# Low-rank product B y on four column strips in plain float32, once per batch

## The chip, the cores and the metric

The kernel runs on one core of a Trainium2 chip. The metric is the time of one execution in microseconds on the device. The engines are TensorE (PE in the rows; PEld is its weight load), VectorE (DVE), ScalarE (ACT), GpSimd (POOL) and SyncE (SP), which issues all transfers here. They run side by side, each in the order of its own program, and wait for each other by semaphores.

## What is computed

For each of 8 batches an adapter number picks a weight W (2048 x 2048) and a pair A (2048 x 16), B (16 x 2048). With x of 512 tokens by 2048 features:

```python
x = x + einsum('bsi,boi->bso', x, W[ids])       # y = x + x W^T
Bx = einsum('bni,bri->bnr', x, B[ids])          # here x is y
out = x + einsum('bnr,bor->bno', Bx, A[ids])    # y + (y B^T) A^T
```

Everything is float32. W is 16 MB and is loaded anew for each batch.

## The kernel before

Features lie on the 128 partitions and tokens on the columns, so x, y and the output are 16 tiles of 128 x 512. A **row** of the program is one batch; it has 8 **steps** S (p = 0 to 7 in the row), and each step makes two tiles of W x (`t` = 0, 1) out of 16 chunks `k` of the contraction, in 4 blocks `c` of 4 chunks.

Float32 values are split: `copy` on ACT rounds a tensor to the type float32r (`x_hi`, `w_hi`), `sub` on DVE makes the rest (`x_lo`, `w_lo`). Per chunk and tile TensorE then runs three matmuls, w_hi x_hi, w_hi x_lo and w_lo x_hi: 96 per step. The blocks' weights come through four buffers: `split_w` for a block waits until TensorE is through with that block of the step before (`blocks_done`), ACT copies, DVE subtracts, SP loads the next into the raw buffer.

At the end of a step DVE adds x to both tiles (`finish_y`, `y_ready`). x is not kept: POOL restores it into `y` as x_hi + x_lo (`y_restored`).

B y is spread over the steps. ACT copies the two new tiles to `y_hi`, DVE makes `y_lo`; ACT and DVE also split two chunks of B into `b_parts` (128 columns: four times 16 columns of the high part beside 16 of the low part). In the next step, ahead of chunk 6 (`BX_AT`), TensorE's `times_b` runs four matmuls of full width into the bank `bx`. After the last of a batch, in step p = 0 of the next row, ACT's `split_t` copies `bx` to `t_parts`, and DVE subtracts in two of its four groups of 32 partitions (rounded part and rest). Ahead of chunk 11 (`A_AT`) of every step `times_a` multiplies by two tiles of A (split into `a_parts`), and DVE's `add_out` writes the output tiles of the batch before.

The order on each engine is that of the code. On ACT in step p = 0: y_hi, split_w block 3, split_x, split_w block 0, b_parts, a_parts, split_w block 1, split_t, split_w block 2. DVE follows in the same order with the subtractions. After the last step a tail runs: finish_y, y_hi, y_lo, four matmuls of B, t_parts, then 16 matmuls by A, each into its own bank, with sums on DVE, ACT and POOL and 8 stores.

Of the kernel before, what the change touches and what calls it, by code (L numbers as in the profile page):

```python
# [37 lines left out]
BX_AT, A_AT = 6, 11  # L38


def low_rank_chain(nc, ids, xT, wT, bT, aT, outT):
# [4 lines left out]
    with ctx:  # L46
# [15 lines left out]
        y_hi, y_lo = sb("y_hi", 2 * TOKENS, f32r), sb("y_lo", 2 * TOKENS, f32r)  # L62
        b_raw = sb("b_raw", CHUNKS * RANK, f32)
        a_raw = sb("a_raw", FEAT, f32)
        b_parts = [sb(f"b_parts{i}", 2 * P, f32r) for i in range(2)]
# [5 lines left out]
        bx = ps("bx")  # L71
# [10 lines left out]
        y_hi_ready, y_lo_ready = sem("y_hi_ready"), sem("y_lo_ready")  # L82
        b_hi_ready, b_ready = sem("b_hi_ready"), sem("b_ready")
        a_hi_ready, a_ready = sem("a_hi_ready"), sem("a_ready")
        bx_done, ta_done = sem("bx_done"), sem("ta_done")
# [43 lines left out]
        def _(sp):  # L129
# [14 lines left out]
            def load_b(b, who):  # L144
                if not isinstance(b, int) or b > 0:
                    sp.wait_ge(b_ready, b * PAIRS)
                sp.dma_start(b_raw[:, :], bT[bass.ds(who, 1), :, :].rearrange("a p n -> p (a n)")).then_inc(b_loaded, 16)
# [14 lines left out]
            def step(b, p, u, prev, more, this, after):  # L162


                S = b * PAIRS + p
                late = isinstance(p, int) and p >= PAIRS - 2
                last = isinstance(p, int) and p == PAIRS - 1
                if not last or more:
                    load_w(S * BLOCKS + 7, 3, 0 if last else p + 1, after if last else this)
                if not late or more:  # L170
                    load_w(S * BLOCKS + 8, 0, p - (PAIRS - 2) if late else p + 2, after if late else this)
                    if last:
                        load_x(b + 1, 2)
                    load_w(S * BLOCKS + 9, 1, p - (PAIRS - 2) if late else p + 2, after if late else this)
                    if last:
                        load_x(b + 1, 3)
                if last:
                    load_a(b, this, prev)
                    if more:
                        load_b(b + 1, after)  # L180
                if prev:
                    store(b - 1, p, u)
                if not late or more:
                    load_w(S * BLOCKS + 10, 2, p - (PAIRS - 2) if late else p + 2, after if late else this)
                if late and not last and more:
                    load_x(b + 1, 0)
                    load_x(b + 1, 1)
# [19 lines left out]
            load_b(0, first)  # L207
# [15 lines left out]
        def _(act):  # L223
# [17 lines left out]
            def step(b, p, u, prev, more):  # L241
                S = b * PAIRS + p
                start = isinstance(S, int) and S == 0
                first = isinstance(p, int) and p == 0
                last = isinstance(p, int) and p == PAIRS - 1
                if not start:
                    if not isinstance(S, int) or S > 1:
                        act.wait_ge(bx_done, S - 1)
                    for t in range(2):
                        act.wait_ge(y_ready, S * 2 - 1 + t)  # L250

                        tile = TILES - 2 + t if first else p * 2 - 2 + t
                        copy(y_hi[:, t * TOKENS:(t + 1) * TOKENS], y[:, tok(tile)]).then_inc(y_hi_ready, 1)
                if not start:
                    split_w(S * BLOCKS + 3, 3, S)
                if first and not start:
                    split_x(b, 3)
                if not last or more:
                    split_w(S * BLOCKS + 4, 0, S + 1)
                    if last:  # L260
                        split_x(b + 1, 0)

                if first:
                    act.wait_ge(b_loaded, b * 16 + 16)
                if not isinstance(S, int) or S > 1:
                    act.wait_ge(bx_done, S - 1)
                copy(b_parts[u][:, :].rearrange("p (k c h r) -> p k c h r", k=2, c=REP, h=2)[:, :, :, 0, :],
                     b_raw[:, bass.ds(p * 2 * RANK, 2 * RANK)].rearrange("p (k c r) -> p k c r", k=2, c=1)
                     .to_broadcast([P, 2, REP, RANK])).then_inc(b_hi_ready, 1)


                if prev:
                    if first:
                        act.wait_ge(a_loaded, b * (16 * P // RANK))
                    copy(a_parts[u][:, :], a_raw[:, bass.ds(p * 2 * P, 2 * P)]).then_inc(a_hi_ready, 1)
                if not last or more:
                    split_w(S * BLOCKS + 5, 1, S + 1)
                    if last:
                        split_x(b + 1, 1)
                if prev and first:  # L280
                    split_t(b, S)
                if not last or more:
                    split_w(S * BLOCKS + 6, 2, S + 1)
                    if last:
                        split_x(b + 1, 2)

            def split_t(b, S):

                act.wait_ge(bx_done, S)
                copy(t_parts[:, :], bx[:, :]).then_inc(t_hi_ready, 1)  # L290
# [22 lines left out]
            act.wait_ge(bx_done, S - 1)  # L313
            for t in range(2):
                act.wait_ge(y_ready, S * 2 - 1 + t)
                copy(y_hi[:, t * TOKENS:(t + 1) * TOKENS], y[:, tok(TILES - 2 + t)]).then_inc(y_hi_ready, 1)
            split_t(BATCH, S)
# [5 lines left out]
        def _(pool):  # L323
# [15 lines left out]

            for k in range(CHUNKS):  # L340
                pool.wait_ge(piece_loaded[k], 32)
# [9 lines left out]
        def _(dve):  # L351
# [20 lines left out]
            def split_y(S, tiles):  # L372
                for t in range(2):
                    dve.wait_ge(y_hi_ready, S * 2 - 1 + t)
                    cols = slice(t * TOKENS, (t + 1) * TOKENS)
                    sub(y_lo[:, cols], y[:, tok(tiles + t)], y_hi[:, cols]).then_inc(y_lo_ready, 1)

            def split_t(b):

                dve.wait_ge(t_hi_ready, b)  # L380
                for q in (1, 3):
                    rows = slice(32 * q, 32 * q + 32)
                    last = sub(t_parts[rows, :], bx[rows, :], t_parts[rows, :])
                last.then_inc(t_ready, 1)
# [19 lines left out]
            def step(b, p, u, prev, more):  # L404
# [5 lines left out]
                if not start:  # L410
                    finish_y(S, before, u)
                    split_y(S, before)
# [4 lines left out]
                if not last or more:  # L417
# [3 lines left out]
                dve.wait_ge(b_hi_ready, S + 1)  # L421
                parts = b_parts[u][:, :].rearrange("p (k c h r) -> p k c h r", k=2, c=REP, h=2)
                sub(parts[:, :, :, 1, :],
                    b_raw[:, bass.ds(p * 2 * RANK, 2 * RANK)].rearrange("p (k c r) -> p k c r", k=2, c=1)
                    .to_broadcast([P, 2, REP, RANK]), parts[:, :, :, 0, :]).then_inc(b_ready, 1)
                if prev:
                    split_a(S - PAIRS, p, u)
                if prev and first:
                    split_t(b)
                if not last or more:  # L430
                    split_w(S * BLOCKS + 5, 1)
                    if last:
                        split_x(b + 1, 1)
                if prev:
                    add_out(S - PAIRS, p, u)
                if not last or more:
# [12 lines left out]

            for k in range(CHUNKS):  # L450
# [14 lines left out]
            split_y(S, TILES - 2)  # L465
# [8 lines left out]
        def _(pe):  # L474
            def times_b(S, u, is_first, is_last):

                pe.wait_ge(b_ready, S)
                pe.wait_ge(y_lo_ready, S * 2)
                for t in range(2):
                    for n, part in enumerate((y_hi, y_lo)):  # L480
                        last = nc.tensor.matmul(bx[:, :], b_parts[1 - u][:, t * P:(t + 1) * P],  # L481
                                                part[:, t * TOKENS:(t + 1) * TOKENS],
                                                start=is_first and t == 0 and n == 0,
                                                stop=is_last and t == 1 and n == 1)
                last.then_inc(bx_done, 1)

# [10 lines left out]
            def step(b, p, u, prev):  # L497
# [3 lines left out]
                second = isinstance(p, int) and p == 1  # L501
                if not isinstance(S, int) or S >= 2:
                    pe.wait_ge(y_ready, S * 2 - 2)
                for c in range(BLOCKS):
# [4 lines left out]
                    for kk in range(KB):  # L509
# [4 lines left out]
                        if k == BX_AT and not start:  # L514
                            if second and prev:
                                pe.wait_ge(t_ready, b)
                            times_b(S, u, second, first)
                        if k == A_AT and prev:
# [17 lines left out]

            row(0, False)
# [3 lines left out]
            times_b(S, 0, False, True)  # L541
# [40 lines left out]
```

## Time and profile before

| | |
|---|---|
| median of 2 runs | 1509.47 us (1509.46 to 1509.49) |
| span of the profiled execution, first to last instruction | 1507.7 us |
| profiled PE busy / DVE / ACT / POOL | 1486.6 / 733.7 / 444.1 / 157.8 us |
| mean granted clock of TensorE | 0.995 |
| matmuls | 6528, 256 of them B y |
| HBM traffic | 177.21 MB read, 33.55 MB written |

The profiler records one execution; that one's own time is its span, and the median of the timed runs is 1.8 us above it. A matmul's recorded duration has a modelled end and overlaps the next, so what a matmul costs is read from start to start. "Granted clock" 1.0 is 2.4 GHz and half of that is 1.2 GHz. The chain is the work that ended last, followed back from the last instruction. Lines are lines of the kernel; L353, L225 and L481 are in helpers (`sub`, `copy`, `times_b`), so groups are told apart by the names of the tiles.

### The profile page before, as it was taken

What the parts mean: (1) busy time and instruction counts of PE and PEld (TensorE: products, weight loads), DVE (VectorE), ACT (ScalarE), POOL (GpSimd) and SP (SyncE); (2) the same over time, 40 slices, a digit from 0 to 9 for tenths busy, and PEclk for the clock granted to TensorE, in tenths of its full rate; (3) what the DMA queues carried; (4) which work ended last, traced back from release to release, by engine and by line L of the source; (5) the groups of instructions that cost most, each with busy time, mean ns of one, the idle gap of its engine ahead of it and who ended that gap; (6) DMA issues with size and microseconds to landing.
All of it is one profiled execution on the core that took longest, in us unless ns stands there. A gap on an engine that the chain in (4) does not pass through costs nothing.

```text
span 1507.7 us, 18911 instructions
## 1 busy us (share of the span) xinstructions
PE 1486.6 (99%) x6528; PEld 1229.3 (82%) x6528; DVE 733.7 (49%) x829; ACT 444.1 (29%) x576; POOL 157.8 (10%) x121
## 2 busy tenths in 40 slices
PE   7999999999999999999999999999999999999996
PEld 6888888888888888888888888888888888888884
DVE  6333454445544464444744446445464444644444
ACT  5222332223322242222422224222242222422221
POOL 0000001011011011010110110101101101111012
PEclk9999999999999999999999999999999999999997
DMA  7232553336433374333733337333373333733224
GB/s 268 98 98 83 196 156 113 111 112 221 143 117 119 111 224 142 119 117 104 247 127 110 111 122 256 112 111 111 119 246 113 123 111 146 214 119 123 99 76 145
DMA packets 57359, 210.96 MB, mean 140 GB/s; under 512 B 7168, under 2 KB 10240, under 8 KB 52736
## 3 DMA queue, kind: packets, MB, share of 16 engines
q1 hardware_dynamic: 57344, 210.79, 41.8%
q8 instruction: 6, 0.10, 0.0%
q14 instruction: 9, 0.07, 0.0%
HBM read 177.21 MB, written 33.55 MB: 140 GB/s over the span
## 4 chain that ended last, share of the span: by engine, by line
PE 98%; POOL 0%; DVE 0%; ACT 0%; SPq 0%; DMA 0%; POOLq 0%; issue 0%; ACTq 0%
PE wx L526 93%; PE bx L481 4%; PE ta L493 2%; POOL y L348 0%; DMA w_raw<-wT 0%; SPq L131 0%; DVE t_parts L353 0%; DVE y_lo L353 0%; POOLq L46 0%; PE ta L551 0%; DVE y L370 0%; DVE x_lo L353 0%; ACT y_hi L225 0%; ACT x_hi L225 0%; ACT t_parts L225 0%
## 5 line engine op out<-in xcount | busy, mean ns | idle before, releaser
L526 PE MATMUL wx<-x_hi,w_hi 128*128 128x512 f32 x2048 | 798.0, 390 | 7.8 <-DVE w_lo L353 7.8
L526 PE MATMUL wx<-x_lo,w_hi 128*128 128x512 f32 x2048 | 797.8, 390 | 0.0
L526 PE MATMUL wx<-x_hi,w_lo 128*128 128x512 f32 x2048 | 797.6, 389 | 0.0
L353 DVE TENSOR_TENSOR w_lo<-w_raw,w_hi 128x1024 fp32r<-128x1024 f32 (+1 forms) x268 | 362.0, 1351 | 441.8 <-ACT w_hi L225 441.6
L225 ACT ACTIVATE w_hi<-w_raw 128x1024 fp32r<-128x1024 f32 (+1 forms) x268 | 272.8, 1018 | 696.6 <-PE wx L526 695.5
L526 PEld LDWEIGHTS wx<-x_hi,w_hi 128*128 128x128 f32 x2048 | 385.1, 188 | 87.8 <-DVE x_lo L353 7.7
L526 PEld LDWEIGHTS wx<-x_hi,w_lo 128*128 128x128 f32 x2048 | 385.1, 188 | 80.1
L526 PEld LDWEIGHTS wx<-x_lo,w_hi 128*128 128x128 f32 x2048 | 385.1, 188 | 80.0
L328 POOL TENSOR_TENSOR y<-x_hi,x_lo (+1 forms) x112 | 151.3, 1374 | 1331.9 <-DVE out_sb L397 1331.9
L225 ACT ACTIVATE y_hi<-y 128x512 fp32r (+1 forms) x128 | 77.8, 633 | 330.1 <-DVE y L370 330.1
L370 DVE TENSOR_TENSOR y<-wx,y 128x512 f32 (+1 forms) x128 | 82.4, 685 | 139.6 <-PE wx L526 139.6
L397 DVE TENSOR_TENSOR out_sb<-ta,y 128x512 f32<-128x512 f32 x112 | 72.1, 686 | 114.7 <-PE ta L493 114.7
L353 DVE TENSOR_TENSOR y_lo<-y,y_hi 128x512 fp32r<-128x512 f32 x128 | 82.8, 689 | 10.7 <-ACT y_hi L225 8.2
L353 DVE TENSOR_TENSOR x_lo<-x_raw,x_hi 128x2048 fp32r<-128x2048 f32 x28 | 67.8, 2421 | 15.2 <-ACT x_hi L225 15.2
L481 PE MATMUL bx<-y_hi,b_parts 128*128 128x512 f32 x128 | 50.4, 394 | 2.9 <-DVE y_lo L353 2.9
L225 ACT ACTIVATE x_hi<-x_raw 128x2048 fp32r<-128x2048 f32 x28 | 53.2, 1900 | 0.0
L481 PE MATMUL bx<-y_lo,b_parts 128*128 128x512 f32 x128 | 50.3, 393 | 0.0
L493 PE MATMUL ta<-t_parts,a_parts 128*128 128x512 f32 x112 | 34.5, 389 | 0.0
L481 PEld LDWEIGHTS bx<-y_hi,b_parts 128*128 128x128 f32 x128 | 24.3, 190 | 8.3 <-issue 3.3
L481 PEld LDWEIGHTS bx<-y_lo,b_parts 128*128 128x128 f32 x128 | 24.3, 190 | 5.0
L353 DVE TENSOR_TENSOR t_parts<-bx,t_parts 32x512 fp32r<-32x512 f32 x16 | 11.0, 690 | 33.0 <-ACT t_parts L225 32.9
L493 PEld LDWEIGHTS ta<-t_parts,a_parts 128*128 128x128 f32 x112 | 21.0, 188 | 4.4
(22 smaller groups left out, 145.3 us busy)
## 6 DMA issues: line engine op xcount, KB each, us to landing
w_raw<-wT SPq DMA_DIRECT2D x252, 512.0 KB, 3.3
x_raw<-xT SPq DMA_DIRECT2D x28, 1024.0 KB, 5.4
outT<-out_sb SPq DMA_DIRECT2D x56, 512.0 KB, 2.6
a_raw<-aT SPq DMA_DIRECT2D x64, 128.0 KB, 6.6
y<-xT SPq DMA_DIRECT2D x16, 256.0 KB, 4.3
outT<-y SPq DMA_DIRECT2D x8, 512.0 KB, 3.8
w_raw<-wT SPq DMA_DIRECT2D x16, 128.0 KB, 4.7
b_raw<-bT SPq DMA_DIRECT2D x8, 128.0 KB, 7.6
```

Of the source, the lines that this page charges most:

```text
L225: return nc.scalar.activation(out, in_, COPY)
L328: nc.gpsimd.tensor_tensor(y[:, tok(p * 2 + t)], x_hi[:, tok(p * 2 + t)], x_lo[:, tok(p * 2 + t)], ADD).then_inc(y_restored, 1)
L353: return nc.vector.tensor_tensor(out, a, b, SUB)
L370: nc.vector.tensor_tensor(here, wx[1 - u][t][:, :], here, ADD).then_inc(y_ready, 1)
L397: nc.vector.tensor_tensor(out_sb[u][:, t * TOKENS:(t + 1) * TOKENS], ta[t][:, :], y[:, tok(p * 2 + t)], ADD).then_inc(out_ready, 1)
L481: last = nc.tensor.matmul(bx[:, :], b_parts[1 - u][:, t * P:(t + 1) * P], part[:, t * TOKENS:(t + 1) * TOKENS], start=is_first and t == 0 ...
L493: last = nc.tensor.matmul(ta[t][:, :], a_parts[u][:, t * P:(t + 1) * P], t_parts[:, :], start=True, stop=True)
L526: last = nc.tensor.matmul(wx[u][t][:, :], w[c][:, own], x[:, cols], start=k == 0 and n == 0, stop=k == CHUNKS - 1 and n == 2)
```

## The change

`y_hi`, `y_lo` and `b_parts` are gone, with their copies and subtractions. `repeat_b` on ACT writes B once per batch into `b_twice`, each chunk's 16 columns twice, unrounded. `times_b` runs once per batch, ahead of chunk 6 of step p = 0 of the next row (and in the tail for the last batch): 16 matmuls, one for each tile of y, with 32 columns of weights and plain float32 operands. Tile `r * 4 + j` goes to column strip j of the array (`tile_position`) and to partitions 32j to 32j+31 of `bx`, so consecutive instructions take strips 0, 1, 2, 3, 0, ... In the built program each of the 16 is two pairs of weight load and matmul, first with the low half of the weights and then with the high half, both on the same strip: 32 pairs per batch. Each of the other matmuls is one pair, as before.

The strips hold four partial sums. ACT copies `bx` to `g_hi` (float32r), DVE makes `g_lo`, and `sum_groups`, ahead of chunk 10, multiplies both by a constant matrix `sel` (0.25 where row and column agree modulo 16) into a new bank `tsum`. From there t_parts is made as before. In step p = 0 `times_a` stands ahead of chunk 14 and no longer of 11. DVE there splits block 1 ahead of `split_t`, and block 2 ahead of add_out. `sel` is made at the start by POOL and DVE. B of a batch is now loaded in step p = 6 of its own row.

```diff
-BX_AT, A_AT = 6, 11
+BX_AT, SUM_AT, A_AT, FIRST_A_AT = 6, 10, 11, 14
+GROUPS = 4
...
 # sync
-                    if more:
-                        load_b(b + 1, after)
...
+                if late and not last:
+                    load_b(b, this)
...
-            load_b(0, first)
...
 # scalar, step
-                    for t in range(2):
-                        act.wait_ge(y_ready, S * 2 - 1 + t)
...
-                        copy(y_hi[:, t * TOKENS:(t + 1) * TOKENS], y[:, tok(tile)]).then_inc(y_hi_ready, 1)
+                if prev and first:
+                    repeat_b(b)
...
+            def repeat_b(b):
+
+                act.wait_ge(b_loaded, b * 16)
+                copy(b_twice[:, :].rearrange("p (k h r) -> p k h r", h=2, r=RANK),
+                     b_raw[:, :].rearrange("p (k h r) -> p k h r", h=1, r=RANK)
+                     .to_broadcast([P, CHUNKS, 2, RANK])).then_inc(b_ready, 1)
+
+            def split_t(b):
+
+                act.wait_ge(bx_done, b)
+                copy(g_hi[:, :], bx[:, :]).then_inc(g_hi_ready, 1)
+                act.wait_ge(sum_done, b)
+                copy(t_parts[:, :], tsum[:, :]).then_inc(t_hi_ready, 1)
...
 # vector
+                dve.wait_ge(g_hi_ready, b)
+                sub(g_lo[:, :], bx[:, :], g_hi[:, :]).then_inc(g_ready, 1)
                 dve.wait_ge(t_hi_ready, b)
                 for q in (1, 3):
                     rows = slice(32 * q, 32 * q + 32)
-                    last = sub(t_parts[rows, :], bx[rows, :], t_parts[rows, :])
+                    last = sub(t_parts[rows, :], tsum[rows, :], t_parts[rows, :])
...
 # tensor
+            def times_b(b, early):
+
+                pe.wait_ge(b_ready, b)
+                if early:
+                    pe.wait_ge(y_ready, b * TILES - 2)
+                for r in range(TILES // GROUPS):
+                    if r == (TILES // GROUPS - 1 if early else 0):
+                        pe.wait_ge(y_ready, b * TILES)
+                    for j in range(GROUPS):
+                        tile = r * GROUPS + j
+                        rows = slice(j * 2 * RANK, (j + 1) * 2 * RANK)
+                        twice = slice(tile * 2 * RANK, (tile + 1) * 2 * RANK)
+                        last = nc.tensor.matmul(bx[rows, :], b_twice[:, twice], y[:, tile * TOKENS:(tile + 1) * TOKENS],
+                                                start=r == 0, stop=r == TILES // GROUPS - 1,
+                                                tile_position=(0, j * 2 * RANK))
                 last.then_inc(bx_done, 1)
+
+            def sum_groups(b):
+
+                pe.wait_ge(g_ready, b)
+                for n, part in enumerate((g_hi, g_lo)):
+                    last = nc.tensor.matmul(tsum[:, :], sel[:, :], part[:, :], start=n == 0, stop=n == 1)
+                last.then_inc(sum_done, 1)
...
-            times_b(S, 0, False, True)
+            times_b(BATCH, True)
+            sum_groups(BATCH)
```

TensorE in step p = 0 of a row with a batch before it, around chunk 6, before (the last matmul of chunk 5, the four of B, the first of chunk 6):

```order
L526 MATMUL wx<-x_hi,w_lo 128x512
L481 MATMUL bx<-y_hi,b_parts 128x512
L481 MATMUL bx<-y_lo,b_parts 128x512
L481 MATMUL bx<-y_hi,b_parts 128x512
L481 MATMUL bx<-y_lo,b_parts 128x512
L526 MATMUL wx<-x_hi,w_hi 128x512
```

The same engine and step now, from the end of chunk 5, and further down the end of chunk 9 with the two new matmuls (`tsum`):

```order
L527 MATMUL wx<-x_hi,w_lo 128x512
L472 REGISTER_ALU
L477 MATMUL bx<-y,b_twice 32x512 x16
L527 MATMUL wx<-x_hi,w_hi 128x512
...
L527 MATMUL wx<-x_hi,w_lo 128x512
L486 MATMUL tsum<-g_hi,sel 128x512
L486 MATMUL tsum<-g_lo,sel 128x512
L527 MATMUL wx<-x_hi,w_hi 128x512
```

Four full-width matmuls in each step have become sixteen of 32 columns in one step of eight, and two of full width. VectorE in step p = 0 now, from the split of A to the output sums:

```order
L347 TENSOR_TENSOR a_parts<-a_raw,a_parts 64x256 [waits a_hi_ready]
L350 REGISTER_ALU
L347 TENSOR_TENSOR w_lo<-w_raw,w_hi 128x1024 [waits w_hi_ready]
L347 TENSOR_TENSOR g_lo<-bx,g_hi 128x512 [waits g_hi_ready]
L347 TENSOR_TENSOR t_parts<-tsum,t_parts 32x512 [waits t_hi_ready]
L347 TENSOR_TENSOR t_parts<-tsum,t_parts 32x512
L350 REGISTER_ALU
L347 TENSOR_TENSOR w_lo<-w_raw,w_hi 128x1024 [waits w_hi_ready]
```

The first `w_lo` here is block 1; it stood behind t_parts and now stands ahead of g_lo, for which TensorE's `tsum` matmuls wait.

## Rows read from the trace of the kernel before

**Rows 1.** The page: span, busy time of the engines, the chain by line.

```profile
span 1507.7 us, 18911 instructions
PE 1486.6 (99%) x6528; PEld 1229.3 (82%) x6528; DVE 733.7 (49%) x829; ACT 444.1 (29%) x576; POOL 157.8 (10%) x121
...
PE wx L526 93%; PE bx L481 4%; PE ta L493 2%; POOL y L348 0%; DMA w_raw<-wT 0%; SPq L131 0%; DVE t_parts L353 0%; DVE y_lo L353 0%; POOLq L46 0%; PE ta L551 0%; DVE y L370 0%; DVE x_lo L353 0%; ACT y_hi L225 0%; ACT x_hi L225 0%; ACT t_parts L225 0%
```

**Rows 2.** Who waited for whom: us in total, times, longest.

```profile
PE wx L526 <- DVE w_lo L353: 7.8, 1, 7.8
...
PE bx L481 <- DVE y_lo L353: 2.9, 1, 2.9
...
PE ta L551 <- DVE t_parts L353: 2.2, 1, 2.2
```

**Rows 3.** The chain, 376 to 400 us: start, length, what, how many.

```profile
375.98 8.39 PE wx L526 x37
384.37 0.91 PE bx L481 x4
385.27 6.80 PE wx L526 x30
392.07 0.45 PE ta L493 x2
```

**Rows 4.** Timeline of TensorE, 384 to 388 us: start, recorded duration, instruction.

```profile
384.20 0.39 PE L481 MATMUL bx<-y_hi,b_parts 128*128 128x512 f32 x1
384.43 0.39 PE L481 MATMUL bx<-y_lo,b_parts 128*128 128x512 f32 x1
...
387.60 0.39 PE L526 MATMUL wx<-x_hi,w_lo 128*128 128x512 f32 x1
387.83 0.39 PE L526 MATMUL wx<-x_hi,w_hi 128*128 128x512 f32 x1
```

**Rows 5.** Timeline of ACT, then of DVE, in the same step.

```profile
388.03 1.06 ACT L225 ACTIVATE w_hi<-w_raw 128x1024 fp32r<-128x1024 f32 x1 [4.12 <-PE wx L526]
389.00 0.58 ACT L225 ACTIVATE t_parts<-bx 128x512 fp32r<-128x512 f32 x1
...
391.03 1.22 DVE L353 TENSOR_TENSOR w_lo<-w_raw,w_hi 128x1024 fp32r<-128x1024 f32 x1
```

**Rows 6.** Groups by line and form: busy us, mean ns, idle before.

```profile
L353 DVE TENSOR_TENSOR w_lo<-w_raw,w_hi 128x1024 fp32r<-128x1024 f32 x252 | 355.2, 1410 | 441.8 <-ACT w_hi L225 441.6
L353 DVE TENSOR_TENSOR y_lo<-y,y_hi 128x512 fp32r<-128x512 f32 x128 | 82.8, 689 | 10.7 <-ACT y_hi L225 8.2
L353 DVE TENSOR_TENSOR t_parts<-bx,t_parts 32x512 fp32r<-32x512 f32 x16 | 11.0, 690 | 33.0 <-ACT t_parts L225 32.9
```

**Rows 7.** The chain in the tail.

```profile
1488.89 2.06 PE bx L481 x4
1490.95 0.02 issue
1490.97 0.61 ACT t_parts L225
1491.58 0.02 issue
1491.60 0.68 DVE t_parts L353
1492.28 0.01 issue
1492.30 0.71 DVE t_parts L353
1493.00 0.14 issue
1493.14 1.19 PE ta L551 x2
```

**Rows 8.** Timeline of the tail: last matmul of W x, sums to y, a matmul of B y.

```profile
1485.57 0.39 PE L526 MATMUL wx<-x_hi,w_lo 128*128 128x512 f32 x1
1486.00 1.29 DVE L370 TENSOR_TENSOR y<-wx,y 128x512 f32<-128x512 f32 x2 [1.29 <-PE wx L526]
...
1489.88 0.63 PE L481 MATMUL bx<-y_hi,b_parts 128*128 128x512 f32 x1
...
1490.30 0.63 PE L481 MATMUL bx<-y_lo,b_parts 128*128 128x512 f32 x1
```

**Rows 9.** Stretches: us, busy and count of PE, PEld, DVE, ACT, POOL; granted clock; DMA share; GB/s.

```profile
1462.90:1485.80 22.90, 22.90 (x102) 18.77 (x100) 9.89 (x11) 4.63 (x7) 3.52 (x2) 1.00 0.38 69
1485.80:1493.10 7.30, 2.21 (x5) 1.16 (x4) 3.96 (x6) 1.76 (x3) 0.00 (x0) 0.67 0.00 0
```

**Rows 10.** Timeline at the start: first work of DVE, first matmul.

```profile
6.60 0.69 DVE L353 TENSOR_TENSOR x_lo<-y,x_hi 128x512 fp32r<-128x512 f32 x1 [6.60 <-ACT x_hi L225]
...
7.77 0.77 PE L526 MATMUL wx<-x_hi,w_hi 128*128 128x512 f32 x1 [7.77 <-DVE w_lo L353]
```

More of the change, by code:

```diff
@@ L61, in low_rank_chain @@
         y = sb("y", TILES * TOKENS, f32)
-        y_hi, y_lo = sb("y_hi", 2 * TOKENS, f32r), sb("y_lo", 2 * TOKENS, f32r)
+        g_hi, g_lo = sb("g_hi", TOKENS, f32r), sb("g_lo", TOKENS, f32r)
+        sel_at, sel_on, sel = sb("sel_at", P, mybir.dt.int32), sb("sel_on", P, mybir.dt.int32), sb("sel", P, f32r)
         b_raw = sb("b_raw", CHUNKS * RANK, f32)
+        b_twice = sb("b_twice", 2 * CHUNKS * RANK, f32)
         a_raw = sb("a_raw", FEAT, f32)
-        b_parts = [sb(f"b_parts{i}", 2 * P, f32r) for i in range(2)]
         a_parts = [sb(f"a_parts{i}", 2 * P, f32r) for i in range(2)]
@@ L70, in low_rank_chain @@
         wx = [[ps(f"wx{i}{t}") for t in range(2)] for i in range(2)]
-        bx = ps("bx")
+        bx, tsum = ps("bx"), ps("tsum")
         ta = [ps(f"ta{t}") for t in range(2)]
@@ L81, in low_rank_chain @@
         y_restored, y_ready = sem("y_restored"), sem("y_ready")
-        y_hi_ready, y_lo_ready = sem("y_hi_ready"), sem("y_lo_ready")
-        b_hi_ready, b_ready = sem("b_hi_ready"), sem("b_ready")
+        g_hi_ready, g_ready, sum_done = sem("g_hi_ready"), sem("g_ready"), sem("sum_done")
+        sel_placed, sel_marked, sel_ready = sem("sel_placed"), sem("sel_marked"), sem("sel_ready")
         a_hi_ready, a_ready = sem("a_hi_ready"), sem("a_ready")
+        b_ready = sem("b_ready")
         bx_done, ta_done = sem("bx_done"), sem("ta_done")
@@ L145, in load_b @@
                 if not isinstance(b, int) or b > 0:
-                    sp.wait_ge(b_ready, b * PAIRS)
+                    sp.wait_ge(b_ready, b)
                 sp.dma_start(b_raw[:, :], bT[bass.ds(who, 1), :, :].rearrange("a p n -> p (a n)")).then_inc(b_loaded, 16)
@@ L245, in step @@
                 last = isinstance(p, int) and p == PAIRS - 1
-                if not start:
-                    if not isinstance(S, int) or S > 1:
-                        act.wait_ge(bx_done, S - 1)
-                    for t in range(2):
-                        act.wait_ge(y_ready, S * 2 - 1 + t)
-                        tile = TILES - 2 + t if first else p * 2 - 2 + t
-                        copy(y_hi[:, t * TOKENS:(t + 1) * TOKENS], y[:, tok(tile)]).then_inc(y_hi_ready, 1)
+                if prev and first:
+                    repeat_b(b)
                 if not start:
@@ L261, in step @@
                         split_x(b + 1, 0)
[L263 to L269, printed above, removed]
                 if prev:
@@ L280, in step @@
                 if prev and first:
-                    split_t(b, S)
+                    split_t(b)
                 if not last or more:
@@ L285, in step @@
                         split_x(b + 1, 2)
-            def split_t(b, S):
-                act.wait_ge(bx_done, S)
-                copy(t_parts[:, :], bx[:, :]).then_inc(t_hi_ready, 1)
+            def repeat_b(b):
[8 more added lines that the diff above has]
+                copy(t_parts[:, :], tsum[:, :]).then_inc(t_hi_ready, 1)
             def row(b, prev, more):
@@ L312, in _ @@
                 copy(w_hi[h][:, :], a_raw[:, h * BLOCK_COLS:(h + 1) * BLOCK_COLS]).then_inc(a_hi_ready, 1)
[L313 to L317, printed above, removed]
+            repeat_b(BATCH)
+            split_t(BATCH)
             for n, tile in enumerate(range(TAIL_TURN - 1, TILES, TAIL_TURN)):
@@ L337, in row @@
                     step(b, p)
+            nc.gpsimd.iota(sel_at[:, :], pattern=[[1, P]], base=P, channel_multiplier=-1).then_inc(sel_placed, 1)
             for k in range(CHUNKS):
@@ L370, in finish_y @@
                     nc.vector.tensor_tensor(here, wx[1 - u][t][:, :], here, ADD).then_inc(y_ready, 1)
[L372 to L376, printed above, removed]
             def split_t(b):
+                dve.wait_ge(g_hi_ready, b)
+                sub(g_lo[:, :], bx[:, :], g_hi[:, :]).then_inc(g_ready, 1)
                 dve.wait_ge(t_hi_ready, b)
@@ L411, in step @@
                     finish_y(S, before, u)
-                    split_y(S, before)
                 if not start:
@@ L420, in step @@
                         split_x(b + 1, 0)
[L421 to L425, printed above, removed]
                 if prev:
                     split_a(S - PAIRS, p, u)
-                if prev and first:
-                    split_t(b)
                 if not last or more:
@@ L433, in step @@
                         split_x(b + 1, 1)
+                if prev and first:
+                    split_t(b)
+                    split_w(S * BLOCKS + 6, 2)
                 if prev:
                     add_out(S - PAIRS, p, u)
-                if not last or more:
+                if (not last or more) and not (prev and first):
                     split_w(S * BLOCKS + 6, 2)
@@ L448, in row @@
                     step(b, PAIRS - 2 + u, u, prev, more)
+            dve.wait_ge(sel_placed, 1)
+            nc.vector.tensor_scalar(sel_on[:, :], sel_at[:, :], RANK - 1, None,
+                                    mybir.AluOpType.bitwise_and).then_inc(sel_marked, 1)
+            dve.wait_ge(sel_marked, 1)
+            nc.vector.tensor_scalar(sel[:, :], sel_on[:, :], 0.0, 0.25, mybir.AluOpType.is_equal,
+                                    mybir.AluOpType.mult).then_inc(sel_ready, 1)
             for k in range(CHUNKS):
@@ L464, in _ @@
             finish_y(S, TILES - 2, 0)
-            split_y(S, TILES - 2)
             split_t(BATCH)
@@ L474, in _ @@
         def _(pe):
[L475 to L484, printed above, removed]
-                last.then_inc(bx_done, 1)
+            def times_b(b, early):
[12 more added lines that the diff above has]
+                                                tile_position=(0, j * 2 * RANK))
+                last.then_inc(bx_done, 1)
+            def sum_groups(b):
[3 more added lines that the diff above has]
+                last.then_inc(sum_done, 1)
             def times_a(n, u, first):
@@ L500, in step @@
                 first = isinstance(p, int) and p == 0
-                second = isinstance(p, int) and p == 1
                 if not isinstance(S, int) or S >= 2:
@@ L513, in step @@
                             pe.wait_ge(*((piece_w_lo, c * PIECES + kk + 1) if kk < PIECES else (w_lo_ready, c + 1)))
[L514 to L518, printed above, removed]
+                        if k == BX_AT and first and prev:
+                            times_b(b, False)
+                        if k == SUM_AT and first and prev:
+                            sum_groups(b)
+                        if k == (FIRST_A_AT if first else A_AT) and prev:
                             if first:
@@ L535, in row @@
                         step(b, q * 2 + u, u, prev)
+            pe.wait_ge(sel_ready, 1)
             row(0, False)
```

## The prediction, before the result

> **What bounds the kernel now.** I read the page's busy times and chain first, then the waits, then one step's timeline. TensorE is busy 1486.6 us of a span of 1507.7 us, and the chain that ended last runs nearly all over its matmuls: 93% by W x, 4% by B y, 2% by the product with A [rows 1]. TensorE waits only three times for anything that matters: 7.8 us for its first operands, then 2.9 us and 2.2 us in the tail, and never inside the 64 steps [rows 2]. So inside the loop a change is worth what it does to the number and the spacing of matmuls, plus any wait that it creates there. DVE and ACT are busy for half and for a third of the span, so work taken from them is worth nothing by itself.
>
> What a matmul costs is read from start to start. 30 of W x take 6.80 us and 4 of B y take 0.91 us [rows 3]; two neighbours start at 384.20 and 384.43 [rows 4]. That is u = 0.2267 us for one matmul of 512 columns, with either kind of operands. The recorded duration is 0.39 us, so 0.16 us of each lies under the next.
>
> **The change, part by part.**
>
> *Removed from TensorE in the loop.* B y runs in steps 1 to 63 (the tail has the last four matmuls): 63 x 4 x u = 57.1 us, all on the chain.
>
> *Removed from ACT and DVE.* The y_hi copies and the 128 y_lo subtractions (82.8 us of DVE [rows 6]) and the b_parts. TensorE didn't wait for them except in the tail [rows 2], so I book nothing in the loop.
>
> *Added: B y in seven rows' first steps.* Each has 32 pairs of weight load and matmul. The trace holds no plain float32 matmul and no strip, so the price has two unknowns.
>
> The first is what one of the 32 costs alone. A low end is u, like each 512-column matmul there is. A high end is 2u = 0.453 us: y isn't split any more, and the kernel before spends one matmul on y_hi and one on y_lo for the same weights [rows 4]; a matmul that takes y unsplit has both parts to push through. I take 2u, since half of the exactness would be lost otherwise; at u the sums below would give 1491 us. The Trainium skill says the same in "FP8 and Floating Point Precision", TensorE Precision Notes: true float32 takes four passes through the array. No run here shows it yet.
>
> The second is how many run at once. All matmuls of the trace fill the array, and none starts nearer than u to the one before [rows 4], so it shows no overlap, and none is the one bound: 32 x 2u = 14.51 us per batch. The other is four strips at once: 8 x 2u = 3.63 us. I take a value between, from the order of the program. In the trace matmuls start in the program's order, each u after the one ahead of it [rows 4]. Here the order is strip 0 low, strip 0 high, strip 1 low, strip 1 high, and so on. The second of a strip can't start before the first has streamed, and it stands ahead of the next strip's first. When it starts, the next strip is free and its matmul can start with it. So each strip's second overlaps the next strip's first, never more: 17 lengths for the 32, 17 x 2u = 7.71 us. That is nearly the 32 u = 7.25 us that a batch's B y costs today.
>
> *Change of shape.* The array goes from full width to strips and back. Below it costs nothing; above it costs the 0.16 us that otherwise lies under the next matmul, twice, 0.33 us. I take 0.33 us.
>
> *Added: the sums.* Two full-width matmuls, 2u = 0.45 us per batch.
>
> *Added: a wait ahead of the sums.* They stand ahead of chunk 10 and need g_lo, which queues on DVE behind w_lo of block 1, which needs w_hi of block 1, which needs TensorE through with that block. Count from the start of chunk 8, which was 387.83 [rows 4]. ACT's w_hi starts 0.20 us later and the next on ACT starts at 1.17 us (389.00); g_hi takes 0.58 us, to 1.75 us [rows 5]. DVE can start w_lo when w_hi ends, at 1.26 us; it takes 1.22 us in that row [rows 5] and 1.41 us in the mean [rows 6], so it ends at 2.5 to 2.7 us. g_lo has the size of y_lo, 0.69 us [rows 6]: 3.2 to 3.4 us, and 0.14 us until a matmul starts behind it, as in the tail [rows 7]. TensorE reaches the place after two chunks of 6 matmuls, 12u = 2.72 us. It waits 0.6 to 0.8 us; I take 0.7. The chain starts at chunk 8, so the length of B y doesn't change this. Behind it t_parts needs about 0.6 + 1.4 us; `times_a` at chunk 14 is 24u = 5.4 us away and covers that. The later output sums delay a store on SP's queue, and behind it one load of block 2, which is needed a whole step later.
>
> *Nothing.* repeat_b stands ahead of split_w on ACT, where two y_hi copies stood; `sel` has until DVE's first work at 6.60 us [rows 10] (if POOL's iota took longer, the start would slip by the excess); B's load lands a step before its use.
>
> Sum in the loop: 7 x (7.71 + 0.33 + 0.45 + 0.70) - 57.1 = 64.3 - 57.1 = **+7.2 us**.
>
> *The tail.* W x ends at 1485.57 + u = 1485.80 [rows 8]. Today it takes until 1493.14 to the first product with A: sums to y, y_hi, y_lo, four matmuls, t_parts [rows 7, 8]. Now 12 of the 16 matmuls need only old tiles, so B y starts at once; the last four need the y sums, done at 1487.29 [rows 8], earlier than they come up. 1485.80 + 0.16 + 7.71 = 1493.67. Then 0.25 us until ACT can read (1490.30 + 0.42 to 1490.97 [rows 7, 8]), g_hi 0.61, g_lo 0.71, 0.14 to start, two matmuls 0.45 and again 0.24, t_parts 0.63 + 1.42, 0.14: 1498.3. That is **5.2 us** later; all behind it moves along.
>
> 1507.7 + 7.2 + 5.2 = 1520.1 us for a profiled span; the median stands 1.8 us above its span, so **1522 us**. With strip lengths a little under 2u (0.427 us) and no cost of shape it would be 1515, with 0.09 us of delay at each change of strip some 10 us more than 1522: 1513 to 1533 is this case's own range.
>
> **Rivals.**
>
> *All four strips at once* (faster). If a strip's second matmul can be handed over while the first still streams, the next strip's first isn't held up, and B y takes 3.63 us per batch: 7 x (3.63 + 1.48) - 57.1 = -21.3, the tail +5.2 - 4.1 = +1.1, together 1489 us; with no cost of shape and slightly shorter lengths 1485. For it: the strips are disjoint in columns and in partitions of `bx`. Against it: the program order above. The Trainium skill bears on both sides: "TensorE: Matmul & The Clock Gate", Part 3, measures 2.38 times for three column tiles at once, but also finds that matmuls start and end strictly in program order. By that ratio, carried to four strips (3.17 times), B y would be an estimated 4.6 us and the whole about 1497 us; its packs hold one matmul per tile, though, where here two follow each other on each strip.
>
> *No overlap* (slower). Then 14.51 us per batch: 7 x (14.51 + 1.48) - 57.1 = +54.8, the tail +5.2 + 6.8, together 1576 us. For it: no row shows two matmuls nearer than u. Against it: nothing two neighbours on different strips share but the queue. It decides if fewer than 10 of the 15 overlaps come about: the time passes 1540 us when B y takes over 10 us.
>
> *The clock falls.* The granted clock is 1.00 in the full-width steps and 0.67 in the tail after an idle stretch [rows 9], where matmuls start 0.42 us apart, that is the 1.2 GHz level [rows 8]. If strips with half of the array at work were treated like idleness, B y would take up to 1.9 times as long, 6.8 us more per batch and also in the tail: up to 1576 us and some microseconds more for the way back, or about 1549 if only half of each stretch is hit. For it: nothing in the trace, since the array is never part filled. Against it: TensorE isn't idle there.
>
> **How the numbers follow.** Pairs overlap 0.52; four at once 0.25; no overlap 0.15; the clock 0.08. The likeliest gives 1522 us (1513 to 1533). For 8 in 10, the range takes in four at once (1485), the pairs and the milder third of the clock case (1550): it leaves out no overlap (0.15) and the rest of the clock (0.05). A measurement of this kernel is told from no change at about 2%, that is below 1479 or above 1540 us. Faster needs four at once and more than I find: 0.02. Slower: no overlap, the clock, and the pairs' worst end, 0.25. Within: 0.73.
>
> **What would show it.** In the changed kernel's timeline of TensorE ahead of chunk 6: starts of the 32 matmuls. Forecast: two nearly together, then about 0.45 us, with 7.7 us from the last matmul of chunk 5 to the first of chunk 6. Starts of four within a few hundredths of each other mean the first rival, equal spacing of 0.45 us the second, a granted clock under 1 in that stretch the third. Seven waits of TensorE for g_lo, 0.6 to 0.8 us each. The last batch's first product with A some 12.5 us after the end of W x. Steps 1 to 7 of a row 0.91 us shorter than before. It would be wrong if a plain float32 matmul costs u, or if a wait for w or x appeared in the shorter steps, where it has none today [rows 2].

## The result, and the profile after

The changed kernel takes 1485.86 us (1485.81 to 1485.91); before it was 1509.47 us. The ratio is 0.985 (95% interval 0.9825 to 0.9867): shorter by 1.5%, less than the 2% from which the prediction tells a change of this kernel, but with an interval that leaves out 1. The prediction said 1522 us, 12.5 us longer than before; it became 23.6 us shorter. The time lies in the stated range, 0.9 us above its low end of 1485 us, but the likeliest case was wrong and its first rival came out. One run of before that stands beside the later experiments took 3908.18 us; it is left out of every median and ratio. The span of the profiled execution is 1484.0 us (before 1507.7).

The page after: span, busy time, chain by line, and the group of B y (columns as in [rows 1] and [rows 6]):

```profile
span 1484.0 us, 18204 instructions
PE 1462.6 (99%) x6544; PEld 1189.7 (80%) x6544; DVE 635.0 (43%) x647; ACT 369.6 (25%) x400; POOL 156.0 (11%) x122
...
PE wx L527 93%; PE bx L477 2%; PE ta L495 2%; DVE w_lo L347 1%; ACT w_hi L227 1%; PE tsum L486 0%; POOL y L342 0%; DVE g_lo L347 0%; DMA w_raw<-wT 0%; SPq L134 0%; DVE t_parts L347 0%; POOLq L47 0%; PE ta L554 0%; DVE x_lo L347 0%; ACT x_hi L227 0%
...
L477 PE MATMUL bx<-y,b_twice 128*32 128x512 f32 x256 | 29.1, 595 | 0.0
```

There are 256 records of B y, 32 for each of 8 batches, as the built program has them. TensorE is still the bound, 24.0 us less busy. B y's part of the chain fell from 4% to 2%, and a piece through ACT and DVE is new (w_hi, w_lo, g_lo).

The chain of one first step, 366 to 391 us, answers [rows 3] (start, length, what, how many):

```profile
365.81 8.61 PE wx L527 x38
374.42 3.57 PE bx L477 x32
377.99 2.96 PE wx L527 x12
380.95 0.02 issue
380.97 1.07 ACT w_hi L227
382.04 0.02 issue
382.06 1.23 DVE w_lo L347
383.29 0.61 DVE g_lo L347
383.90 0.04 issue
383.94 0.73 PE tsum L486 x2
```

B y takes 3.57 us for a batch, where 7.71 us was forecast. Behind it stands the wait that was forecast ahead of the sums, and the chain goes through the very instructions named: w_hi and w_lo of block 1, then g_lo.

How many records run at once is seen by counting the instructions on `bx` from 374.20 us to a moving end (columns as in [rows 9], without POOL; the number behind x counts those begun):

```profile
374.20:374.34 0.14, 0.00 (x0) 0.00 (x0) 0.00 (x0) 0.00 (x0) 1.00 1.07 439
374.20:374.40 0.20, 0.05 (x4) 0.05 (x8) 0.00 (x0) 0.00 (x0) 1.00 1.10 451
374.20:374.80 0.60, 0.45 (x4) 0.16 (x8) 0.00 (x0) 0.00 (x0) 1.00 0.85 341
374.20:374.84 0.64, 0.49 (x8) 0.19 (x12) 0.00 (x0) 0.00 (x0) 1.00 0.84 339
374.20:375.22 1.02, 0.87 (x8) 0.29 (x12) 0.00 (x0) 0.00 (x0) 1.00 0.62 249
374.20:375.26 1.06, 0.91 (x12) 0.32 (x16) 0.00 (x0) 0.00 (x0) 1.00 0.60 240
```

Four records begin within 0.06 us, and four more every 0.43 to 0.45 us: 8 lengths for 32 records, at a granted clock of 1.00. Since one strip runs one record at a time (the run with one strip below), the four are the first of each strip, and strip 1's first begins ahead of strip 0's second, which stands before it in the program. Eight weight loads come ahead of the second four, so the loads of each strip's low and high half are both through while only four matmuls run.

TensorE's timeline around B y, from the last matmul of chunk 5 to the first two of chunk 6:

```profile
374.03 0.39 PE L527 MATMUL wx<-x_hi,w_lo 128*128 128x512 f32 x1
374.35 3.64 PE L477 MATMUL bx<-y,b_twice 128*32 128x512 f32 x32
377.92 0.50 PE L527 MATMUL wx<-x_hi,w_hi 128*128 128x512 f32 x1
378.26 0.40 PE L527 MATMUL wx<-x_lo,w_hi 128*128 128x512 f32 x1
```

B y's first record begins 0.32 us after the matmul ahead of it, and the first full-width matmul behind it needs 0.34 us to the next start; between full-width neighbours it is 0.23 us.

The same around the sums, with the wait:

```profile
383.26 0.39 PE L527 MATMUL wx<-x_hi,w_lo 128*128 128x512 f32 x1
383.94 0.50 PE L486 MATMUL tsum<-g_hi,sel 128*128 128x512 f32 x1 [0.29 <-DVE g_lo L347]
384.28 0.39 PE L486 MATMUL tsum<-g_lo,sel 128*128 128x512 f32 x1
384.51 0.39 PE L527 MATMUL wx<-x_hi,w_hi 128*128 128x512 f32 x1
```

383.26 + 0.23 to 383.94 is 0.45 us of wait, and the first matmul behind it needs 0.34 us to the next start instead of 0.23.

The tail in the chain, for [rows 7]:

```profile
1461.50 3.62 PE bx L477 x32
1465.12 0.02 issue
1465.14 0.60 ACT g_hi L227
...
1466.52 0.75 PE tsum L486 x2
...
1469.46 1.19 PE ta L554 x2
```

### The profile page after: what moved, and what is told of

Same layout as the page of the kernel before. It is cut to its first block, busy times and chain, and to the rows that moved or that the text cites. A ratio compares the mean times of both kernels' runs of the same rounds, so it can differ in the third digit from the quotient of the medians.

```text
span 1484.0 us, 18204 instructions
## 1 busy us (share of the span) xinstructions
PE 1462.6 (99%) x6544; PEld 1189.7 (80%) x6544; DVE 635.0 (43%) x647; ACT 369.6 (25%) x400; POOL 156.0 (11%) x122
## 4 chain that ended last, share of the span: by engine, by line
PE 97%; DVE 1%; ACT 1%; POOL 0%; SPq 0%; DMA 0%; issue 0%; POOLq 0%
PE wx L527 93%; PE bx L477 2%; PE ta L495 2%; DVE w_lo L347 1%; ACT w_hi L227 1%; PE tsum L486 0%; POOL y L342 0%; DVE g_lo L347 0%; DMA w_raw<-wT 0%; SPq L134 0%; DVE t_parts L347 0%; POOLq L47 0%; PE ta L554 0%; DVE x_lo L347 0%; ACT x_hi L227 0%
## 5 line engine op out<-in xcount | busy, mean ns | idle before, releaser
L347 DVE TENSOR_TENSOR w_lo<-w_raw,w_hi 128x1024 fp32r<-128x1024 f32 (+1 forms) x268 | 357.5, 1334 | 551.8 <-ACT w_hi L227 551.8
L477 PE MATMUL bx<-y,b_twice 128*32 128x512 f32 x256 | 29.1, 595 | 0.0
L347 DVE TENSOR_TENSOR a_parts<-a_raw,a_parts 64x256 fp32r<-64x256 f32 x56 | 23.7, 424 | 1.7
L227 ACT ACTIVATE a_parts<-a_raw 128x256 fp32r<-128x256 f32 (+1 forms) x56 | 22.3, 399 | 0.0
L477 PEld LDWEIGHTS bx<-y,b_twice 128*32 128x32 f32 x256 | 7.5, 109 | 17.2 <-issue 17.2
L347 DVE TENSOR_TENSOR t_parts<-tsum,t_parts 32x512 fp32r<-32x512 f32 x16 | 11.0, 690 | 11.7 <-ACT t_parts L227 11.6
L347 DVE TENSOR_TENSOR x_lo<-y,x_hi 128x512 fp32r<-128x512 f32 x16 | 11.1, 692 | 8.4 <-ACT x_hi L227 8.1
L227 ACT ACTIVATE x_hi<-y 128x512 fp32r<-128x512 f32 x16 | 10.1, 632 | 8.5 <-DMA w_raw<-wT 7.5
```

The source lines that it names most:

```text
L227: return nc.scalar.activation(out, in_, COPY)
L347: return nc.vector.tensor_tensor(out, a, b, SUB)
L477: last = nc.tensor.matmul(bx[rows, :], b_twice[:, twice], y[:, tile * TOKENS:(tile + 1) * TOKENS], start=r == 0, stop=r == TILES // GROUPS ...
```

## The experiments

All are made from the changed kernel. They ran on three chips. Before took 1507.82 us beside the runs with one and two strips and with four and eight records in a row, 1509.55 us beside the one with six in a row, and 1507.8 us (median of six, 1507.2 to 1509.6) beside the last four. The three of the last part were timed four times each, all others once.

**One, two, four strips.** The list gives each tile's strip (here for two strips; for one strip it is all zeros, and 32 rows); `g_hi` and `g_lo` are made of the same rows only:

```diff
-                for r in range(TILES // GROUPS):
...
-                    for j in range(GROUPS):
-                        tile = r * GROUPS + j
+                strips = [0, 1, 0, 1, 0, 1, 0, 1, 0, 1, 0, 1, 0, 1, 0, 1]
+                for tile, j in enumerate(strips):
...
-                    last = nc.tensor.matmul(tsum[:, :], sel[:, :], part[:, :], start=n == 0, stop=n == 1)
+                    last = nc.tensor.matmul(tsum[:, :], sel[0:64, :], part[0:64, :], start=n == 0, stop=n == 1)
```

> The 16 plain float32 matmuls go to strips 0, 1, 0, 1 only; the sums then contract 64 rows. In the changed kernel 4 of the 32 records start together, every 0.445 us, which the program's order of low half, high half of one strip, then the next strip, does not give. Theory A, each strip waits only for itself: 2 records at once, 16 lengths, 7.1 us per batch where it is 3.66 us, 8 x 3.46 = 28 us more, about 1513 us. Theory B, the four that start together are low and high half of two strips: still four at once, 3.6 us, about 1486 us.

> All 16 plain float32 matmuls on strip 0, the sums contract 32 rows. Theory A, each strip waits only for itself: one record after the other, 32 x 0.445 = 14.2 us per batch, 8 x 10.6 = 85 us more than the changed kernel, about 1570 us. Theory B, both halves of a pair run at once: 16 x 0.445 = 7.1 us, about 1514 us. It also gives the price of one record alone, between 0.227 us and 0.453 us by the prediction.

Measured: 1515.35 us with two strips and 1568.6 us with one. Their chains have, in this order:

```profile
378.80 6.99 PE bx L476 x32
```

```profile
384.79 13.85 PE bx L476 x32
```

13.85, 6.99 and 3.57 us for one, two and four strips: 3.88 times as fast with four. Theory B falls, since a pair on one strip runs one half after the other. A record alone costs 13.85 / 32 = 0.433 us.

**How many records a strip holds.** Same edit, full `sel`, with these lists (a tile is two records, so two, four and three tiles in a row for one strip are four, eight and six records):

```diff
+                strips = [0, 0, 1, 1, 2, 2, 3, 3, 0, 0, 1, 1, 2, 2, 3, 3]   # e_pairs
+                strips = [0, 0, 0, 0, 1, 1, 1, 1, 2, 2, 2, 2, 3, 3, 3, 3]   # e_strip_major
+                strips = [0, 0, 0, 1, 1, 1, 2, 2, 2, 3, 3, 3, 0, 1, 2, 3]   # e_threes
```

> Strips in the order 0 0 1 1 2 2 3 3, twice: four records in a row for one strip. If records of another strip pass those that wait for their own strip, without limit: four at once, 3.66 us, about 1486 us. If nothing passes a waiting record: 25 lengths, 11.1 us per batch, about 1545 us. A limit of a few waiting records lies between.

> Strips in the order 0 0 0 0 1 1 1 1 2 2 2 2 3 3 3 3: eight records in a row for one strip. If records of another strip pass without limit: 3.66 us per batch, about 1486 us. If nothing passes a waiting record: 29 lengths, 12.9 us, about 1560 us. With a limit of n records that wait for one strip, strip 1 starts when 8 - n of strip 0 have ended, which the starts will show.

Measured: 1487.39 us and 3.61 us per batch with four records in a row; 1528.24 us and 8.79 us with eight. The chains, in this order:

```profile
375.37 3.61 PE bx L476 x32
```

```profile
380.28 8.79 PE bx L476 x32
```

In the second, the count of begun records from 380.20 us:

```profile
380.20:380.31 0.11, 0.10 (x1) 0.10 (x2) 0.00 (x0) 0.00 (x0) 1.00 0.57 223
380.20:380.75 0.55, 0.54 (x2) 0.22 (x3) 0.00 (x0) 0.00 (x0) 1.00 0.34 134
380.20:381.63 1.43, 1.42 (x4) 0.47 (x5) 0.00 (x0) 0.00 (x0) 1.00 0.40 106
380.20:381.96 1.76, 1.75 (x6) 0.48 (x7) 0.00 (x0) 0.00 (x0) 1.00 0.52 151
```

Four records begin one after the other, and then two at once: the fifth of strip 0 with the first of strip 1, which is the ninth in the program. (One strip runs one record at a time, so the two are on different strips, and one of them is recorded with 617 ns like the very first, the four between with 592.) So a record does begin ahead of three that stand before it and wait for strip 0, but not while a fifth waits for its place. The rule that fits both runs: each strip holds four records, one that runs and three that wait, and only a fifth holds up all behind it. By it eight in a row take 3 x 4 + 8 = 20 lengths, 8.7 us at 0.433 us each. (The expectation's "8 - n" counts the running record among the n.) Five weight loads have begun with the fourth record, so of the three that wait only the next has its weights on the way. The run with six in a row was made to test the rule:

> Strips in the order 0 0 0 1 1 1 2 2 2 3 3 3 0 1 2 3: six records in a row for one strip. From the starts of the run with eight in a row: a strip holds four records (one that runs and three that wait), and a fifth holds up everything behind it. Then strip 1 starts 2 lengths after strip 0, strip 2 after 4, strip 3 after 6, and the last record ends after 6 + 8 = 14 lengths of 0.44 us = 6.2 us per batch: 8 x 2.6 = 21 us more than the changed kernel, about 1507 us. If a strip held only two or three: 18 or 16 lengths, 1521 or 1514 us. If the limit is one on all waiting records together and not per strip (the run with four in a row had nine waiting and ran four at once), the starts would not be 2 lengths apart.

Measured: 1507.74 us, and 6.21 us per batch where 6.2 was expected. Its chain, and the count from 377.70 us:

```profile
377.71 6.21 PE bx L476 x32
```

```profile
377.70:378.10 0.40, 0.40 (x2) 0.08 (x3) 0.00 (x0) 0.00 (x0) 1.00 0.93 379
377.70:378.60 0.90, 0.90 (x4) 0.26 (x6) 0.00 (x0) 0.00 (x0) 1.00 0.72 291
377.70:379.00 1.30, 1.30 (x6) 0.37 (x8) 0.00 (x0) 0.00 (x0) 1.00 0.84 271
377.70:379.50 1.80, 1.80 (x9) 0.58 (x12) 0.00 (x0) 0.00 (x0) 1.00 0.80 262
```

One record per length twice, then two, then three at once: each strip begins two lengths after the one before. (For two or three held, the expectation should have read 20 or 17 lengths; both are excluded by 6.21 us.)

**Plain float32 without strips.** Each chunk of B is written eight times side by side, and the sums fall away:

```diff
+                nc.scalar.activation(b_wide[:, :].rearrange("p (k h r) -> p k h r", h=8, r=RANK),
+                     b_raw[:, :].rearrange("p (k h r) -> p k h r", h=1, r=RANK)
+                     .to_broadcast([P, CHUNKS, 8, RANK]), COPY, scale=0.5).then_inc(b_ready, 1)
...
+                for tile in range(TILES):
+                    if tile == (12 if early else 0):
+                        pe.wait_ge(y_ready, b * TILES)
+                    last = nc.tensor.matmul(bx[:, :], b_wide[:, tile * P:(tile + 1) * P], y[:, tile * TOKENS:(tile + 1) * TOKENS],
+                                            start=tile == 0, stop=tile == TILES - 1)
```

> Plain float32 without strips: B's 16 columns stand eight times side by side (times 0.5), the 16 matmuls per batch fill the array and sum up in bx, and there are no partial sums, no g, no sel. If a record's price is that of one strip alone (0.433 us) and only the strips let them overlap: 32 x 0.433 = 13.9 us per batch, no sums and no wait for them, 7 x 13.9 - 57.1 = +40 us and some 9 us in the tail, about 1557 to 1561 us. If strips themselves make the plain float32 matmul dear, so that full width would overlap or cost less: near the time of before or under it.

Measured: 1556.51 us, and in the chain:

```profile
384.21 13.73 PE bx L460 x32
```

0.429 us for a record, as on one strip alone. The gain is the strips' and not the number format's: that alone costs 49 us against before on this chip.

**The wait ahead of the sums, and the change of shape.** All three ran on one chip.

```diff
-BX_AT, SUM_AT, A_AT, FIRST_A_AT = 6, 10, 11, 14
+BX_AT, SUM_AT, A_AT, FIRST_A_AT = 6, 11, 11, 14
```

> The two matmuls with sel stand ahead of chunk 11 and no longer of chunk 10; all else as in the changed kernel. There TensorE waits 0.45 us for g_lo in each of seven rows, and its first matmul behind the wait takes 0.11 us longer. If that wait is on the path: 7 x 0.45 to 0.56 = 3.2 to 3.9 us less than the changed kernel. If it is only moved to the next thing (t_parts for the product with A at chunk 14, which then has 3 chunks = 4.1 us for some 2.9 us of work): no gain.

> The changed kernel itself once more, on the same chip as the others of this call, so that differences of a few microseconds can be read: about 1486 us, 0.985 of before.

```diff
-                        if k == BX_AT and first and prev:
-                            times_b(b, False)
+                        if k in (BX_AT - 1, BX_AT) and first and prev:
+                            times_b(b, False, range(0, 2) if k < BX_AT else range(2, 4))
```

> The 16 strip matmuls come in two visits, 8 ahead of chunk 5 and 8 ahead of chunk 6, so that the array changes to strips and back twice per batch in the loop. The prediction took 0.33 us for one such visit's two changes; the changed kernel's rows show about 0.09 us ahead of the first strip matmul and 0.11 us at the first full-width one. If changing shape costs that much: 7 x 0.2 = 1.4 us more than the changed kernel, up to 7 x 0.33 = 2.3 us; if it is free: nothing.

Measured: 1481.96 us (0.983 of before, 0.981 to 0.9845) with the sums one chunk later, 1486.08 us (0.986, 0.9838 to 0.9873) for the changed kernel again, 1488.65 us (0.987, 0.9854 to 0.989) with two visits. The runs of each lie within 0.8 us. One chunk later saves 4.1 us (3.2 to 3.9 were expected), 0.59 us per row, a little over the 0.56 us of wait and slow first matmul: nothing took the wait's place. Its timeline has no wait:

```profile
383.95 0.39 PE L527 MATMUL wx<-x_hi,w_lo 128*128 128x512 f32 x1
384.18 0.39 PE L486 MATMUL tsum<-g_hi,sel 128*128 128x512 f32 x1
384.40 0.39 PE L486 MATMUL tsum<-g_lo,sel 128*128 128x512 f32 x1
384.63 0.39 PE L527 MATMUL wx<-x_hi,w_hi 128*128 128x512 f32 x1
```

This version beats both kernels. The second visit costs 2.6 us (1.4 to 2.3 were expected), 0.37 us for a change to strips and back.

## Why the prediction was wrong

*The step that failed* is the overlap: "The second of a strip can't start before the first has streamed, and it stands ahead of the next strip's first ... never more: 17 lengths for the 32". Its first half holds, as one strip shows. The conclusion doesn't: a record that waits for its own strip doesn't hold up those for other strips until a strip holds four. With two in a row per strip, all four strips have work before a fifth comes to any, so it is 8 lengths. B y came to 3.57 us and not 7.71 us: 8 x 4.1 = 33 us of the 36 us between forecast and result. The order of starts, "each u after the one ahead of it", was read from matmuls that all fill the array; nothing in that trace could tell what independent strips do, so 0.52 for one case was too sure. The Trainium skill's page "TensorE: Matmul & The Clock Gate" says in Part 3 that matmuls start strictly in program order; across strips that doesn't hold here (the ninth began with the fifth). The same part of the Trainium skill measures 2.38 times for three column tiles; these runs give 3.88 for four.

*The price of a record* was nearly right: 2u was taken, 0.453 us, and it is 0.43 us. The low end u is excluded. The Trainium skill says in "FP8 and Floating Point Precision", TensorE Precision Notes, that true float32 takes four passes through the array. The runs agree: two records for each tile, each of nearly two lengths u.

*The change of shape* was taken at 0.33 us; a visit costs 0.37 us. *The sums* were right at two matmuls: 0.45 us where nothing waits ahead of them (384.18 to 384.63 in the run with the later sums).

*The wait ahead of the sums* was named in place and chain. It is 0.45 us instead of 0.6 to 0.8, since w_lo took 1.23 us and not up to 1.41, g_lo's record begins ahead of the end of w_lo's and adds 0.61 us and not 0.69, and TensorE started 0.04 us after g_lo and not 0.14. With the first matmul's 0.11 us it costs 0.56 us.

*The removed part* closes the sum. A row takes 182.54 us from first step to first step (208.05 to 390.59 in the chain, for the pieces behind the product with A) and took 8 x 23.12 = 184.96 us: 2.42 us less, which is 7.25 us removed and 4.8 us added (3.4 + 0.4 for B y with its change of shape, 0.45 + 0.56 for the sums). Seven of these and seven steps of 0.91 us in the first row make 23.3 us. The work taken from DVE and ACT, 99 us and 75 us, bought nothing visible beside that.

*The tail* was forecast 5.2 us longer by 7.71 us of B y; by the rival's 3.63 us it was 1.1 us, and measured it is 8.34 us from the last matmul of W x to the first with A instead of 7.57: 0.8 us.

*The rest*, 1.2 us, is most likely no effect of the change. TensorE's first matmuls start 0.43 us apart, later ones 0.23 us; the wide spacing ended at 10.96 us now and at 13.46 us before, so that by 16 us 29 matmuls had begun and before only 24 (first row before, second now):

```profile
7.00:16.00 9.00, 8.23 (x24) 6.58 (x25) 7.10 (x15) 6.56 (x14) 0.00 (x0) 1.00 0.96 327
7.00:16.00 9.00, 8.17 (x29) 6.65 (x30) 7.17 (x15) 6.57 (x14) 0.00 (x0) 1.00 0.97 326
```

The traces of the changed kernel and of the experiments have 25 to 30 there, with nearly the same start in their programs. The spacing is that of the 1.2 GHz level [rows 8], but the granted clock of these stretches reads 1.00, so the rows don't show the level itself. Whether the same makes before vary from 1507.2 to 1509.6 us isn't shown: only one trace of it is kept, and six matmuls more or fewer are worth 1.4 us of these 2.4.

*The rivals.* No overlap is excluded as a case of this kernel, but it is what one strip shows (1568.6 us; the prediction gave 1576). The clock's fall is excluded by the granted clock of 1.00 with four strips and with one (384.80 to 398.60 us), and from the second full-width matmul behind the strips on the starts are 0.23 us apart again. *Four at once* is the rival that came out. Its own sum gave 1489 us, and the time is 3 us lower: 1.5 us by the shorter record and 1.0 us by the shorter wait, and 1.2 us by the start, which no term had. The low end of 1485 us was this rival with shorter records and no cost of shape; the runs do show that cost, and the wait and the start brought the time as low instead. That it lies inside by 0.9 us is partly luck.

## What to carry to other kernels

A matmul with 32 columns of weights uses one of four strips: put consecutive ones on different column strips and count lengths per strip, not records, as long as no more than four records in a row go to one strip (four were free here, six were not). Plain float32 costs two records of 0.43 us for 512 columns, so in a kernel like this one, bound by TensorE, it paid only where strips ran side by side; gather such matmuls in one place, since each visit costs 0.37 us. A consumer that waits for a chain through ACT and DVE should be placed by counting that chain from the event that gates its first link; here one chunk later gave 4 us for nothing.

## What the runs showed of the hardware

- Four records on four column strips begin within 0.06 us, and 32 run 3.88 times as fast as on one strip (3.57 against 13.85 us; 6.99 us on two).
- A strip holds four records, one running and three waiting; a fifth holds up all behind it (8.79 us for eight in a row, 6.21 us for six, 3.61 us for four). What lies behind the number four was not looked into.
- A plain float32 record of 512 columns costs 0.43 us alike on 32 and on 128 columns of weights.
- The first full-width matmul after strips (377.92 us) or after 0.45 us of wait (383.94 us) takes 0.34 us to the next start instead of 0.23 us. A second visit to the strips costs 0.37 us.
